# Three of eight memory heads multiplied out, five fetched, through a ring of 32 rows

### What does this kernel compute?

```python
def _pk(x, Wq_pk, pk_keys):
    q = (x @ Wq_pk).reshape(b, n, P, HEADS, DIM_KEY).transpose(2, 0, 1, 3, 4)
    sim = jnp.einsum('pbnhd,pkhd->pbnhk', q, pk_keys)
    scores, idx = jax.lax.top_k(sim, PK_TOPK)                  # 16 of 64, twice
    index = (idx0[..., :, None] + idx1[..., None, :]).reshape(...)
    score = (scores[0][..., :, None] + scores[1][..., None, :]).reshape(...)
    final_scores, pk_idx = jax.lax.top_k(score, FINAL_TOPK)    # 16 of 256
    return jax.nn.softmax(final_scores, axis=-1), jnp.take_along_axis(index, pk_idx, axis=-1)
...
k = jnp.einsum('bnhk,bnhkd->bnhd', kv_scores, keys_table[ind])      # 8 heads, 4096 x 64 each
v = jnp.einsum('bnhk,bnhkd->bnhd', kv_scores, values_table[ind])
```

### What does the change do?

ND, the number of heads multiplied out, goes from 2 to 3, and 80 rows are fetched for each pair and token slot instead of 96, in five chunks of 16. The ring holds two chunks (32 fetches) instead of three, and goes on from pair to pair, so a chunk's place depends on the count of all chunks. VectorE spreads the weights chunk by chunk (five small instructions a pair instead of two larger ones). The last fetched head's 16 columns are turned by two accumulating matmuls with a zero part. The three order strings are new, with one pattern repeated for the middle pairs. Some buffers share memory with others to make room for the third table, and the table of the second head is loaded earlier, from SyncE's queue.

```diff
...
-PE_ORDER, ACT_ORDER, DVE_ORDER = ...
+PE_ORDER, ACT_ORDER, DVE_ORDER = ...
...
-ND = 2
+ND = 3
 NG = NH - ND
 TC = 16
 CHUNKS = P * NG // 8 // TC
 CHUNKS_A = 4
 ROWS = CHUNKS * TC
-RING = ROWS // 2
+RING = 2 * TC
+PARTS_FREE = 2 * RING // TC
 PIECES = 8 * ND
 TILES = NKV // P
...
-        fidx = sb("fidx", [P, NH * TOPK])
+        fidx = sb("fidx", [P, HALF + 3 * TOPK])
+        last_w = sb("last_w", [P, 3 * TOPK])
...
-        v2 = sb("v2", [P, NH, C])
...
-        o2T = sb("o2T", [P, 512])
...
+        v2 = k_exp[:, 1, 0:4, :].rearrange("p h (n d) -> p (h n) d", n=2)
+        o2T = k_exp[:, 1, 4:8, :].rearrange("p h x -> p (h x)")
...
-        sq3 = sb("sq3", [P, 8, D3])
+        sq3 = packed[:, at["mask_l"][0]:at["mask_l"][0] + 2 * P].rearrange("p (h d) -> p h d", d=D3)
...
-            return c % (CHUNKS // 2) * TC + in_chunk(k)
+            return c % 2 * TC + in_chunk(k)
...
+                if p == 1:
+                    load_table(eng, 1)
...
-                            eng.indirect_dma_start(gath[:, slot(c, k), :], None, a["table"],
+                            eng.indirect_dma_start(gath[:, slot(CHUNKS * p + c, k), :], None, a["table"],
...
-                if 0 in halves and c % (CHUNKS // 2) == 0:
-
-                    eng.wait_ge(s_wl, 2 * p + c // (CHUNKS // 2) + 1)
+                if 0 in halves:
+                    eng.wait_ge(s_wl, CHUNKS * p + c + 1)
...
-                        g, lo = t // 4 * 32, TPAD + slot(c, k) * TW - t % 4 * NH
+                        g, lo = t // 4 * 32, TPAD + slot(CHUNKS * p + c, k) * TW - t % 4 * NH
                         ins = eng.matmul(sums[g:g + 32, c % 4 * P:(c % 4 + 1) * P], w_live[:, lo:lo + 32],
-                                         gath[:, slot(c, k), :], start=(t % 4 == 0), stop=(t % 4 == 3))
+                                         gath[:, slot(CHUNKS * p + c, k), :], start=(t % 4 == 0), stop=(t % 4 == 3))
...
-                    load_table(eng, 1)
+                    load_table(eng, 2)
...
-                for at, v in ((256, fidx), (384, picks)):
-                    for n, size in ((0, HALF), (1, 32)) if part is None else ((0, HALF),) if part == 0 else ((1, 32),):
-                        for lo in range(0, P, size):
-                            ins = eng.matmul(room[lo:lo + size, at + n * HALF:at + n * HALF + size],
-                                             v[lo:lo + size, n * HALF:n * HALF + size],
-                                             ident[lo:lo + size, lo:lo + size], start=True, stop=True)
+                for at, v, last in ((256, fidx, fidx[:, HALF:]), (384, picks, last_w)):
+                    if part != 1:
+                        for lo in (0, HALF):
+                            ins = eng.matmul(room[lo:lo + HALF, at:at + HALF], v[lo:lo + HALF, 0:HALF],
+                                             ident[lo:lo + HALF, lo:lo + HALF], start=True, stop=True)
+                    if part != 0:
+                        for lo in range(0, P, 32):
+                            for n in range(2):
+                                ins = eng.matmul(room[lo:lo + 32, at + HALF:at + HALF + TOPK],
+                                                 last[lo:lo + 32, TOPK * (1 - n):TOPK * (3 - n)],
+                                                 ident[lo:lo + 32, lo + 16 * n:lo + 16 * n + 16],
+                                                 start=(n == 0), stop=(n == 1))
...
-                lookups = [(h, n, 0, NC8, pos20, candi8) for h, n in ((0, 4), (4, 2))] + \
-                          [(h, 2, 8, NC, pos50, candi_) for h in (0, 2, 4)]
+                lookups = [(h, n, 0, NC8, pos20, candi8) for h, n in ((0, 4), (4, 1))] + \
+                          [(h, n, 8, NC, pos50, candi_) for h, n in ((0, 2), (2, 2), (4, 1))]
...
             def rows(p):
-                for n in range(2):
-                    eng.wait_ge(s_search, p + 2 if p > 0 else n + 1)
-                    eng.wait_ge(s_gu, CHUNKS + 2 * CHUNKS * p + n * CHUNKS)
-                    eng.tensor_tensor(w_live[:, TPAD:].rearrange("p (t x) -> p t x", x=TW)[:, :, 0:NH],
-                                      bc(w_of[p % 2][:, n * RING:(n + 1) * RING], [NH], [2]), bc(m16[:, :], [RING], [1]),
+                for c in range(CHUNKS):
+                    g = CHUNKS * p + c
+                    eng.wait_ge(s_search, p + 2 if p > 0 else c // CHUNKS_A + 1)
+                    eng.wait_ge(s_gu, 2 * (g + 1))
+                    lo = TPAD + g % 2 * TC * TW
+                    eng.tensor_tensor(w_live[:, lo:lo + TC * TW].rearrange("p (t x) -> p t x", x=TW)[:, :, 0:NH],
+                                      bc(w_of[p % 2][:, c * TC:(c + 1) * TC], [NH], [2]), bc(m16[:, :], [TC], [1]),
                                       ALU.mult).then_inc(s_wl, 1)
                     yield
```

More of the change, by code:

```diff
@@ L47 @@
 PE_ORDER = (
[L48 to L52, removed]
@@ L53 @@
-    "rbfbfffrbdrdfffbdbrddbddbdddrdbddbddrdrddddddbrdrbbrddbdbddrdsddrbddbddbrbddddrbbddbddddrbddbrddbdbd"
-    "rddbdbdrdddddddrdddddddrdrdbddbrbddbdbdbdrbdbrbddddbbdbrddbbbrbbbrrrrrrrrrbbbbbbbbbbbbbbbbb"
+    "xffxffffffffffffffffffbfffffffsffffffsfffrrdfrffddddffrdfdfdddrdfrdfdddrddfffffdfffrddrdfddsddfdfddd"
+    "frrddfdfdfddddffrdfrdfdrffdrfdfffffffrdddfdddrbdffrbddbbfbddddfbfdfdbbddfsfddbddfrrddrddrrddrbddbddb"
+    "drdddbddbrddddbddbdrdddbddbrddfdddbrfrbbfdbddbfddfffffffddbddfbddbddbsfdfdddbfddrrdfdfbfddbddddfrfrr"
@@ new lines @@
+    "frddbddbddrrddbddbdrdddbddbrddfdddbrfrbbfdbddbfddfffffffddbddfbddbddbsfdfdddbfddrrdfdfbfddbddddfrfrr"
+    "frddbddbddrrddbddbdrdddbddbrddfdddbrfrbbfdbddbfddfffffffddbddfbddbddbsfdfdddbfddrrdfdfbfddbddddfrfrr"
+    "frddbddbddrrddbddbdrdddbddbrddfdddbrfrbbfdbddbfddfffffffddbddfbddbddbsfdfdddbfddrrdfdfbfddbddddfrfrr"
+    "frddbddbddrrddbddbdrdddbddbrdddddbrbbdrbbddddbddbddbddsddbddrrdrdbbddbdrrdddbddbddrddbddrrddbddddrbd"
+    "dbddddrdddddbrdbddbrddbddbdddrdbddbddrbddbdrddrdbbddbrdrdddbddbddddbddbddddbddbdddddddbbbbbbbbbbbbbb"
@@ L55 @@
+    "bbb"
 )
 ACT_ORDER = (
[L57 to L61, removed]
@@ L62 @@
-    "dffffbddbddbdddbdddddbbddrrdddddbbdbdsddbbdbddsddbdddbddbddbbbbbddddbbdddbdddbrddrbdbdbdddbddddbdddd"
-    "ddddddddddrrddbbbddbbddbbddbbddbbbbbddbbdbdbbbbbbrrrrbbbbbbbbbbbbbbbbbbbbbb"
+    "xffffffffffffffffffffbffffsfffffffffsfsfddfdffdddfdfddffdffdddddffddffddfdfdfsffdfdrrddfddsfddfddddd"
+    "fdfdfddfdfddfrfrfdfddffffddffffffddddfdfbdbbfddbbdbdsdfbdddfbfdfbbddfbbsbfddfdbddffdrddrddrddbddbddr"
+    "dbddbdddbddddbdddbdddbdbddddbbbffdbdbdfbfddffbfdfsffdddbddbbfddfbbbsddfbddbdddfddfdfdbfddfdbrfddrfdr"
@@ new lines @@
+    "ffddbddrdbdddbdddbdddbdbddddbbbffdbdbdfbfddffbfdfsffdddbddbbfddfbbbsddfbddbdddfddfdfdbfddfdbrfddrfdr"
+    "ffddbddrdbdddbdddbdddbdbddddbbbffdbdbdfbfddffbfdfsffdddbddbbfddfbbbsddfbddbdddfddfdfdbfddfdbrfddrfdr"
+    "ffddbddrdbdddbdddbdddbdbddddbbbffdbdbdfbfddffbfdfsffdddbddbbfddfbbbsddfbddbdddfddfdfdbfddfdbrfddrfdr"
+    "ffddbddrdbdddbdddbdddbdbdddbbbdbbdbddsdbdddbddbbddsbbbddddbddrddbbdddrdbddbdddrdbdddbrdddddbdddbddbd"
+    "dddddddbbbddbddbdddbddbddddbddbbddbbbddrbdrdbdbdddrdbddbdddrdbdddbdddbdddbddbddddbbbbbbbbbbbbbbbbbbb"
@@ L71 @@
-    "dddbbdbbdssrbffdsddbbfsddbbssddfssffdssffsdbssssddssbdffrffbfddbbbbbbdfdffffbbfdbdddbbddddbbdbbddbdd"
-    "dddssrsdsbbddssbddbsddssdsdsbsddsssddssbdddddbddbbbrbbbddddddbbdbdddddbbbbbbdbdddddddddddddddddddddr"
-    "ddbbbbddddbbddbddbbbbbbbbbbbbbbbbrbbbbbbbbbbbbbbbbbbbbbbb"
+    "ffxfxxffffffffffffffffffssfssssfssffsffsssssssffssfssfssfssssfsdrrfddfrddddfdfdfffddrdsdsddfsddfsdsf"
+    "fdsffddsddssdfsfdsfddsfsddsfdsdsddfsrrddfrdfdddfdfdfffddddfdrffffdfdssffsfdsfddbbfsddbbsddfsddfbsddf"
+    "bssddfsbddfsbbbdfssdssbddsrbbddrrdddddrddddddbbdbdddddbrdbdddddbbdbbddbffdssdfbbddsbbddfsdffsdfsfddb"
@@ new lines @@
+    "sbddsfdsfdsfddbssfbbbddfssbddsbbfddsddfsrrddfrdddfdfbbdfdbdddrddddbdbrdddddbbdbbddbffdssdfbbddsbbddf"
+    "sdffsdfsfddbsbddsfdsfdsfddbssfbbbddfssbddsbbfddsddfsrrddfrdddfdfbbdfdbdddrddddbdbrdddddbbdbbddbffdss"
+    "dfbbddsbbddfsdffsdfsfddbsbddsfdsfdsfddbssfbbbddfssbddsbbfddsddfsrrddfrdddfdfbbdfdbdddrddddbdbrdddddb"
+    "bdbbddbffdssdfbbddsbbddfsdffsdfsfddbsbddsfdsfdsfddbssfbbbddfssbddsbbfddsddfsrrddfrdddfdfbbdfdbdddrdd"
+    "ddbdbrdddddbbdbbddbdsssdbbsbbsddsddsddbsddbssddsbddssbbbddssddsbddsrbbddrrdddddbbrdbdddddbdbdddddrdd"
@@ L74 @@
+    "bbdbbddbdddddrdddbbddbbddddrdddddbbddddddbdbbbdddbbbddddddbbdbdddddbdbdddddbbdbbddbdddbbbbbbbbbbbbbb"
+    "bbbbbbbbb"
 )
@@ L900, in _ @@
             eng.wait_ge(s_mask, 1)
-            eng.nop().then_inc(s_gu, CHUNKS)
+            eng.nop().then_inc(s_gu, PARTS_FREE)
             def setup():
@@ L1006, in copy_sums @@
             def copy_sums(p, n):
-                eng.wait_ge(s_gu, CHUNKS + 2 * CHUNKS * p + (2 * CHUNKS_A, 2 * CHUNKS)[n])
+                eng.wait_ge(s_gu, PARTS_FREE + 2 * CHUNKS * p + (2 * CHUNKS_A, 2 * CHUNKS)[n])
                 size = (CHUNKS_A, CHUNKS - CHUNKS_A)[n] * P
@@ L1015, in copy_turned @@
                     eng.wait_ge(s_vt, p)
```

(20 more changed lines are left out.)

### Where does the old version spend its time?

The page is one execution under the profiler, slowest core; times in us unless marked ns, Lnnn a source line. Parts: engine busy times, 40 slices in busy tenths (PEclk is TensorE's granted clock), DMA queues, the critical chain, the costliest instruction groups (busy, mean ns, idle before and its releaser), DMA issues.

```text
span 1184.8 us, 18565 instructions
## 1 busy us (share of the span) xinstructions
PE 800.3 (68%) x6088; PEld 594.6 (50%) x6088; DVE 828.0 (70%) x3169; ACT 444.1 (37%) x1316; POOL 782.7 (66%) x781
## 2 busy tenths in 40 slices
PE   3463775776777768676778768767786577885163
PEld 2342454555566555564556555545465456653142
DVE  3389699699738995599648994699758976543024
ACT  0311322333533335433353335423543364562042
POOL 0004777777777777777777777777777777777600
PEclk9656567776757867876687867967788688895555
DMA  9303512411511511124212421121111111112100
GB/s 337 142 1 122 171 52 69 167 51 49 194 51 49 192 52 51 50 53 149 92 49 53 178 66 50 49 53 46 52 50 51 50 50 51 51 51 55 45 0 2
DMA packets 31792, 93.26 MB, mean 79 GB/s; under 512 B 13904, under 2 KB 13904, under 8 KB 28368
## 3 DMA queue, kind: packets, MB, share of 16 engines
q0 software_dynamic: 24576, 50.38, 15.6%
q1 hardware_dynamic: 4496, 35.65, 7.8%
q10 hardware_dynamic: 2624, 6.04, 1.5%
HBM read 91.76 MB, written 0.26 MB: 78 GB/s over the span
## 4 chain that ended last, share of the span: by engine, by line
POOL 37%; DVE 26%; PE 15%; issue 14%; ACT 5%; DMA 2%; DVEq 0%; POOLq 0%; SPq 0%; ACTq 0%
POOL gath L528 37%; DVE dense_s L1425 2%; DVE dense_s L1416 2%; DVE fidx L1324 1%; PE front L661 1%; DMA gath<-in_table,idx_live 1%; PE front L556 1%; ACT sp L1079 1%; PE back L807 1%; DVE sims L1323 1%; PE front L873 1%; DVE sims L1321 1%; PE sums L699 1%; DMA xw<-in_xw 1%; PE front L561 1%
## 5 line engine op out<-in xcount | busy, mean ns | idle before, releaser
L528 POOL DMA_INDIRECT gath<-in_table,idx_live x768 | 780.0, 1016 | 238.6 <-issue 228.5
L873 PE MATMUL front<-dense_t,table_live 128*128 128x128 f32 x1024 | 172.8, 321 | 54.3 <-ACT dense_t L916 54.0
L873 PEld LDWEIGHTS front<-dense_t,table_live 128*128 128x128 f32 x1024 | 149.4, 224 | 80.1 <-ACT dense_t L916 53.0
L1130 ACT ACTIVATE dense_e<-dense_s,bias 128x512 f32<-128x512 f32 x128 | 92.6, 723 | 147.1 <-DVE dense_s L1425 144.9
L1416 DVE SCALAR_TENSOR_TENSOR dense_s<-dense_s,dense_e 128x512 f32<-128x512 f32 x128 | 88.6, 692 | 54.3 <-ACT dense_e L1130 52.5
L916 ACT ACTIVATE dense_t<-front 128x512 f32<-128x512 f32 x128 | 76.1, 595 | 95.2 <-PE front L885 94.9
L699 PE MATMUL sums<-gath,w_live 128*32 128x128 f32 x1536 | 80.6, 343 | 40.6 <-DMA gath<-in_table,idx_live 36.0
L1425 DVE SCALAR_TENSOR_TENSOR dense_s<-dist 128x512 f32<-128x512 f32 x128 | 88.0, 687 | 22.6 <-PE front L885 20.4
L885 PE MATMUL front<-packed,dense_s 128*128 128x128 f32 x512 | 93.1, 312 | 9.9 <-DVE dense_s L1416 9.9
L699 PEld LDWEIGHTS sums<-gath,w_live 128*32 128x32 f32 x1536 | 46.9, 133 | 68.8 <-DMA gath<-in_table,idx_live 35.7
L885 PEld LDWEIGHTS front<-packed,dense_s 128*128 128x128 f32 x512 | 71.1, 164 | 16.5 <-issue 16.0
(11 more groups left out here) (301 smaller groups left out, 1704.4 us busy)
## 6 DMA issues: line engine op xcount, KB each, us to landing
xw<-in_xw SPq DMA_DIRECT2D x16, 1024.0 KB
xT<-in_xT SPq DMA_DIRECT2D x8, 2048.0 KB
gath<-in_table,idx_live POOLq DMA_INDIRECT x768, 2.6
packed<-in_packed ACTq DMA_DIRECT2D x1, 1665.5 KB, 20.6
packed<-in_packed ACTq DMA_DIRECT2D x1, 1434.5 KB, 12.1
packed<-in_packed ACTq DMA_DIRECT2D x1, 490.0 KB, 6.6
out_h<-out_sb ACTq DMA_DIRECT2D x8, 32.0 KB
table_live<-in_table SPq DMA_DIRECT2D x1, 0.5 KB, 26.8
```

Of the source, the lines that this page charges most:

```text
L528: eng.indirect_dma_start(gath[:, slot(c, k), :], None, a["table"], bass.IndirectOffsetOnAxis(idx_live[:, side, t:t + 1], axis=0))\
L873: ins = eng.matmul(FB[3][:, h * P:(h + 1) * P], table_live[:, h, j + m, :], dense_t[:, m * P:(m + 1) * P], start=(j + m == 0), stop=(j + m ...
L1130: eng.activation(dense_e[:, :], dense_s[:, k % 3, :], ACT.Exp, bias=bias_of[p % 2][:, k // 8:k // 8 + 1])\
```

### What were the times without the change?

| what | value |
|---|---|
| time, median of 3 runs | 1184.84 us (1184.54 to 1185.67) |
| profiled execution: own time / span | 1186.64 us / 1184.8 us |
| busy: PE, DVE, ACT, POOL | 800.3, 828.0, 444.1, 782.7 us |
| chain that ended last, by engine | POOL 37%, DVE 26%, PE 15%, issue 14%, ACT 5%, DMA 2% |
| fetches (L528) | 768 |
| wait of POOL for the first indices | 98.4 us, once |
| mean granted TensorE clock | 0.739 |

### Did it help?

About level: a run takes 0.38% less time than it did.

The kernel with the change takes 1179.05 us (median of 8 runs, 1177.17 to 1181.84) against 1183.80 us before (8 runs, 1181.39 to 1185.67). The ratio is 0.9962 with a 95% interval of 0.9947 to 0.9978: 4.75 us, 0.4%, faster. The profiled execution has a span of 1179.8 us; before it was 1184.8 us.

A forecast was written before the change was run, and what follows sets the result against it. POOL's fetches were taken to bound the kernel before (126 us a pair), DVE the changed one (117 us a pair). Eight pairs saving 8 x 9 = 72 us, with start and end hardly changed, gave 1113, rounded to 1110 us, range 1055 to 1165.

The forecast's parts named there:

- Before the change the fetching engine sets the pace: Kernel before, each pair: 96 fetches on POOL at 1.31 us each were said to take 126 us and bound the pair.
- POOL therefore never rests, and both others have room.: Kernel before, middle stretches of 125 us: POOL always fetching or issuing, DVE busy only 98 to 102 us, PE 87 to 91.
- POOL's rate, 1.31 us a fetch: Fetches on POOL: 1016 ns each plus 0.30 us of issue, 1.31 us together.
- The bounds of each engine: Work per pair after the change: POOL 105 us, DVE about 109 us, PE about 104 us, DVE being the fullest.
- I put a pair at 117 us, 93% of it DVE.: Each pair after the change: 117 us, above DVE's 109 for fixed orders and the smaller ring; eight pairs save 72 us.
- The start, up to the first indices, and the end, after the last sums, hardly change.: Both ends of the kernel, outside the eight pairs: claimed to stay nearly as they were, so only the pairs save time.
- The way to the other side: Late ring parts and unissued fetches make a pair 128 us instead of 126, ending at 1200 us; slower given 0.07.

### Why was the prediction wrong?

The forecast was 1110 us (1055 to 1165), a gain of 74 us; the change gave 4.75 us, 1179.05 us. The main cause is that the fetching engine, which the change relieves, had not set the pace of the pairs: the other engines, each in its fixed order, kept that pace without it, and the fetches held only the end. From the first pair's indices to the last pair's, as VectorE has them ready, it took 856.2 us before and 855.0 us after. The end then follows 61 to 62 us after the later of two events, the last fetched sums and the last dense product. The change brought the fetched sums 38 us sooner (1123.8 to 1085.4 us) and the dense product 50 us later (1068.1 to 1118.2 us). So the later of the two moved by 5.6 us, and the span by 5.0 us.

*"Before the change the fetching engine sets the pace"*, and *"POOL therefore never rests, and both others have room."* This is the step that failed first. POOL's rate, 1.31 us a fetch, was read rightly; that it set the pace of the others was not so. With half of the fetches left out of the kernel before, it took 1160.40 us against 1183.92 us, and those 24 us came at the end alone: the last indices were ready at 953.8 us instead of 954.6 us and the last dense product was taken at 1066.3 instead of 1068.1 us, while the last fetched sums came at 1095.5 instead of 1123.8 us. POOL took the indices of the second to the eighth pair 16 to 51 us after they were ready, and the others lost next to nothing by it before the last pair. Removing fetches from that kernel could not have paid 72 us, even with no dense work added.

*The bounds of each engine.* The forecast put a pair at 105 us for POOL, 109 for VectorE and 104 for TensorE. Measured in the middle pairs were 330.23 / 3 = 110 us busy for VectorE and 301.88 / 3 = 101 us for TensorE, and a fetch still took 1023 ns and 0.30 us of issue. These terms held.

*"I put a pair at 117 us, 93% of it DVE."* This step failed by 11 us in the middle pairs, which took 128.2 us, with the premise in it: that the fullest engine, with some loss for waits, sets the pace. Nor had the pair been 126 us before, but 127.9 us as POOL takes the indices and 131.2 us as VectorE has them ready. Two things stood above 117 us. First a loop. In the new orders a pair's indices come when POOL has been idle for 17 us, so the fetches stand still between two pairs; then the smaller ring holds them 5.0 us more, and TensorE waits for the rows. With a ring of 48 fetches in the changed kernel the wait for the ring went from 25.9 to 0.9 us, the middle pairs to 124.9 us and the kernel to 1160.52 us. With half of the fetches left out of it they went to 122.9 us and the kernel to 1128.65 us. Second, below the loop stands a pace of about 123 us that VectorE's load does not set: with half of the fetches left out and 7 us a pair taken from VectorE as well the middle pairs took 123.3 us. So 117 us was out of reach of these orders even with half of the fetches. What exactly makes the 123 us, TensorE's work or the round trips of a piece between VectorE, ScalarE and TensorE, stays open.

The Trainium skill, in "Perfetto Trace Analysis", section "Identifying the Most-Contended Engine", takes the engine with the highest occupancy for the one to optimise first, and judges TensorE by other measures. By that rule VectorE, at 109.6 of 122.9 us with half of the fetches left out, would be next. In the middle pairs the trace does not bear it out, since with VectorE at 102.7 us the pair stayed at 123.3 us; outside them the kernel did get shorter, 1111.33 us against 1128.65 us. The section "Optimization Strategy" of the same page says that the same gap repeating for a stretch can mean that there is not room for the next tile. Here the trace agrees: the gap of 4.5 to 6.0 us ahead of the fetches of the third to the seventh pair went with a third chunk in the ring. The longer gap before it, 16.9 us of waiting for indices in the fifth to the seventh pair, did not: it became 18.2 us.

*"The start, up to the first indices, and the end, after the last sums, hardly change."* The end failed as well: from the last fetched sums to the end it was 61 us and became 94 us, because the dense product of the last pair, which had come 56 us ahead of those sums, now came 33 us behind them. When POOL took the last indices, 16 of 128 dense pieces were still to be done before the change and 38 of 192 after it. From there to the end it was 188.5 us before, when POOL took them 41.6 us late, and 216.2 us after; with the third head left out for the last pair alone it was 195 us, the last dense product came at 1094.4 us, and the kernel took 1161.28 us. The start moved by 4 us.

*The way to the other side.* It saw ring parts that TensorE frees late and a pair of 128 us in place of 126, and priced that as a loss of 16 us. The pair of 128.2 us was there, but it was no loss, as the pair had been 127.9 us before. The waits lay elsewhere too: VectorE waited only 8.3 us in all for ring parts, POOL 25.9 us, and TensorE 51.3 us for rows.

### What carries over to other kernels?

When an engine is busy all the time, find out what the others would do without it before counting the difference to their busy time as gain: leaving out half of its work in the kernel before would have shown 24 us, not 72, and all of it at the end. Mark the turns on more than one engine: marks on the engine that lags show only where it stands, and by VectorE's marks nothing was gained from the first pair to the last. When queues have fixed orders, look for the same bubble with the same length in every turn: it can mark a loop whose length is the sum of its parts, and only a part on the loop (here the wait for the ring) shortens it. Where two streams meet at the end, work moved from one to the other pays only until the other comes last: here one came 38 us sooner, the other 50 us later, and 5 us were left.

### What did the runs show of the hardware?

The fetches were as fast beside a fuller VectorE as before: 1023 ns each with VectorE busy for 76% of the span, 1016 ns at 70%. VectorE's two dense operations (f32) took 219 and 225 ns on 64 columns and 685 and 686 ns on 512, a third of the time for an eighth of the columns.
